# A vision tower with routed experts on one core: the shared weights' split and the first shared product inside the front, the first slot's weights asked for before the row lists, and a tail in another order

## The chip, the cores and the metric

The kernel runs on one core of one Trainium2 chip. The metric is the device time in microseconds of one execution; the median of three runs before the change is 479.15 us (477.42 to 479.25).

## What is computed

Eight images of 256 x 256 in three colours become one sequence of 256 tokens of 256 channels each (2048 tokens in all). Cut to what matters:

```
edge = |scharr_x(gray)|/2 + |scharr_y(gray)|/2             # the tokeniser
h = layernorm(edge + long_convolution(edge) + edge * D)     # by a Fourier transform
logits = relu(h @ Wr1 + br1) @ Wr2 + br2                   # router, 8 experts
gates = softmax(logits); the best 2 per token, reweighted
out = silu(h @ Ws1 + bs1) @ Ws2 + bs2                      # shared expert, 256 -> 1024 -> 256
out += sum over the 2 chosen experts of w * (silu(h @ We1[e] + be1[e]) @ We2[e] + be2[e])
result = layernorm(h + out)
```

All of it is in float32; a product is made of three float32r matmuls (high by high, high by low, low by high), for which weights, tokens and hidden values are each split into a high and a low part.

## The kernel before, in words

Each engine runs a list of instructions written out by hand, with waits on semaphores; nothing is scheduled by a planner. There are two blocks, `front` and `experts`, and all engines meet between them.

`front` treats the images in four pairs: gray values, stencil matmuls, the convolution by Fourier matmuls, moments, normalisation (ACT), transposition of the normalised rows `hln` to `xT` (PE into PSUM, ACT copies out), the router's hidden layer (`hidden`, `relu`) and `logits`. SP writes the normalised rows to `rows_d` in DRAM and loads the shared weights `raw1`, `raw2` long before they are used. DVE does moments and scales, POOL (GpSimd) sums the products of the convolution.

`experts` works in units of 256 tokens: four shared units (u = 0 to 3), then 24 slots of routed tokens (full ones of 256, half ones of 128 rows), then the last four shared units. For a unit PE does a first product `g1` (L1086 for whole units, L1079 and L1081 for half ones), ACT the silu into `scratch` (L969), ACT or POOL the high part of it (L975, L904), DVE the low part (`h1l`, L1200), and PE the second product `g2` (L1101). A slot's weights are loaded by SP once the slot's expert is known (`s_pos`), split by ACT (`w1h`, L940; `w2h`, L946) and DVE (`w1l`, L1171; `w2l`, L1176); its rows are gathered from `rows_d` by POOL (L910), transposed by PE (L1115) and split (`xh`, `xl`). Two weight versions and two x tiles are kept in turn.

Between the first shared units DVE also does the whole routing, a chain of small steps (`step` waits for its own result): softmax, the two best, ranks by PE, positions, two 0/1 tables that PE multiplies into the inverse list (L1136), then `sources` (which row each slot takes, L1348; the gathers wait for it) and `slot_e` (which expert, L1364; the loads wait for it), in this order. The shared W1 is split in four parts at the block's start (L1007, L1251), W2 later (L946 and L1176), and `h1l(2, ...)` and `give(0)` stand before the sources.

In the tail the slots' results come back from DRAM in eight pieces, `mix(b)` adds them with their gates to `acc` (L1399), `give` and `last_y` (L1209, L1407) add the shared units, `moments` (L1383, L1387), `deviation` (ACT, L1037), `scale` (L1416, L1418) and `normalise` (L1042 on ACT, L1424 on DVE) finish the batches, and SP stores them (L882). Batches of tiles are 0 to 7, 8 to 11, 12 and 13, 14 and 15.

Of the kernel before, what the change touches and what calls it, by code (L numbers as in the profile page):

```python
# [22 lines left out]
P = 128  # L23
# [60 lines left out]

def front(nc, A, keep):
# [13 lines left out]
    with ExitStack() as ctx:  # L99
# [9 lines left out]
        gray = sb("gray", [P, 2, LH, 4, M + 2], F32R)  # L109
# [9 lines left out]
        stencil = sb("stencil", [P, 2, 2, 3, P], F32R)  # L119
        seam = sb("seam", [18, 2, 2, P], F32R)  # L120
        seam_split = sb("seam_split", [18, 3, 2])
        half_abs = sb("half_abs", [P, 2, 2, W2])
# [5 lines left out]
        far = sb("far", [P, MP, NB])  # L128
# [4 lines left out]
        prod = sb("prod", [P, 3, 2, 2, W2])  # L133

# [13 lines left out]
        r1T = scratch[0:R1, :]  # L148
# [32 lines left out]
        HID = [bank[4], bank[5], bank[6], bank[4]]  # L181
# [127 lines left out]
        def _(act):  # L309
# [44 lines left out]

            def relu(g):
# [81 lines left out]
        @block.tensor  # L437
        def _(pe):
# [79 lines left out]
            def hidden(g):  # L518

                if g == 0:  # L520
                    pe.wait_ge(s_early, 96)
                    pe.wait_ge(s_prod, 6 * PAIRS)
                elif g == 3:
                    pe.wait_ge(keep["s_relu"], 1)
# [4 lines left out]
                mm.then_inc(s_r1, 1)  # L529

# [50 lines left out]
            hidden(1)  # L581
            transposes(2)
# [3 lines left out]
            logits(1)  # L586
            logits(2)
            transposes(3)
            hidden(3)
            logits(3)  # L590

        @block.vector
        def _(dve):
# [114 lines left out]
            scale(2)  # L708
            moments(3)
            scale(3)  # L710


def experts(nc, A, keep, out):
# [19 lines left out]
    def version(u):  # L733
        return 0 if u < FIRST else min(u - FIRST + 1, SLOTS + 1)

# [19 lines left out]
    with ExitStack() as ctx:  # L755
# [6 lines left out]
        b1T = sb("b1T", [P, (E + 1) * IC])  # L762
# [4 lines left out]
        w1_hi, w1_lo = sb("w1_hi", [P, 2, 2, I], F32R), sb("w1_lo", [P, 2, 2, I], F32R)  # L767
        w2_hi, w2_lo = sb("w2_hi", [P, 2, IC, M], F32R), sb("w2_lo", [P, 2, IC, M], F32R)
        x_split = sb("x_split", [P, 2, 2, 2, T], F32R)
# [40 lines left out]
        s_b1t, s_b1c = sem("s_b1t"), sem("s_b1c")  # L810
# [8 lines left out]
        s_w1h, s_w1l, s_w2h, s_w2l = sem("s_w1h"), sem("s_w1l"), sem("s_w2h"), sem("s_w2l")  # L819
        s_xs = [sem("s_xs0"), sem("s_xs1")]  # L820
        s_xt, s_xh, s_xl = sem("s_xt2"), sem("s_xh"), sem("s_xl")
        s_bias = sem("s_bias")
        s_part_h, s_part_l = sem("s_part_h"), sem("s_part_l")
        s_g1, s_sum, s_silu, s_g2 = sem("s_g1"), sem("s_sum"), sem("s_silu"), sem("s_g2")
# [17 lines left out]
        BATCHES = ((0, 4), (4, 6), (6, 7), (7, 8))  # L842
# [5 lines left out]
        def _(sp):  # L848
            def load_w1(v, e):
                if v >= 2:  # L850
                    sp.wait_ge(s_w1l, v - 1)
                else:
                    sp.wait_ge(s_inverse, 1)
                sp.dma_start(raw1[v % 2], A["W1"][e]).then_inc(s_raw1[v % 2], 16)

            def load_w2(v, e):
                if v >= 2:
                    sp.wait_ge(s_w2l, v - 1)
                else:
                    sp.wait_ge(s_inverse, 1)  # L860
                sp.dma_start(raw2[v % 2], A["W2"][e]).then_inc(s_raw2[v % 2], 16)
# [19 lines left out]
            def store(t0, t1):  # L881
                sp.dma_start(out[t0 // 2:t1 // 2].rearrange("b (h p) m -> p (b h) m", p=P), acc[:, t0:t1, :]  # L882
                             ).then_inc(s_out, 16)

            for n, (b0, b1) in enumerate(BATCHES):
# [4 lines left out]
                store(2 * b0, 2 * b1)  # L890
# [44 lines left out]
        def _(act):  # L935
            def w1h(v):
                act.wait_ge(s_raw1[v % 2], 16 * (v // 2) + 16)
                if v >= 2:
                    act.wait_ge(s_g1, PAIRS1 * (v + FIRST - 2))
                act.activation(w1_hi[:, v % 2], raw1[v % 2], ACT.Copy).then_inc(s_w1h, 1)  # L940

            def w2h(v):
                act.wait_ge(s_raw2[v % 2], 16 * (v // 2) + 16)
# [599 lines left out]
```

## Time and profile before

| | us |
|---|---|
| runs: median (lowest, highest) | 479.15 (477.42, 479.25) |
| profiled execution | 476.34 |
| its span, first to last instruction | 474.5 |
| PE busy | 439.3 (93%) |
| DVE, ACT, POOL busy | 352.5, 313.4, 234.1 |
| start of `experts` (first ACT instruction) | 118.64 |
| first slot's first product | 170.95 |
| mean granted clock of PE | 0.986 |

PE, DVE, ACT, POOL and SP are the engines; an instruction is named by its line in the kernel, and out<-in are tiles. A busy PE is not a PE at its peak, since matmuls overlap. An idle engine costs only where the end of the kernel waits for it, so the table says where to look and not what a change is worth.

### The profile page before, as it was taken

To read this page: it belongs to the slowest core of one execution; us is meant where nothing else is said; L and a number is where in the kernel's file an instruction comes from. 1 tells how busy PE (TensorE), PEld (TensorE's weight loads), DVE (VectorE), ACT (ScalarE), POOL (GpSimd) and SP (SyncE) were. 2 spreads that over 40 slices of the span, in tenths; PEclk is the share of its full clock that TensorE was granted. 3 is DMA by queue.
4 is the path that set the end of the run, shared out by engine and by line. 5 is a ranking of instruction groups with operands and counts; after the bars stand their busy time and mean duration, and the time that the engine had idled before them with its cause. 6 is when DMAs were issued, how large, how long until landed. Compare 5 with 4: busy or idle time off the path is not lost.

```text
span 474.5 us, 9042 instructions
## 1 busy us (share of the span) xinstructions
PE 439.3 (93%) x3414; PEld 399.2 (84%) x3414; DVE 352.5 (74%) x486; ACT 313.4 (66%) x578; POOL 234.1 (49%) x162
## 2 busy tenths in 40 slices
PE   2889999987799999999999999999999999999993
PEld 1766557433799999999999999999999999999993
DVE  4853965730899679788778888878888888767887
ACT  6863223333974478687867868786876878675492
POOL 3021799740000436486967858686785867231000
PEclk9999999998799999999999999999999999999998
DMA  8354421111000497478657757865775777115505
GB/s 285 101 158 145 158 125 44 46 44 44 1 2 2 147 363 278 165 257 305 238 214 258 275 200 242 302 233 207 286 244 200 273 268 259 46 42 179 189 1 177
DMA packets 28209, 83.08 MB, mean 175 GB/s; under 512 B 3509, under 2 KB 18430, under 8 KB 21382
## 3 DMA queue, kind: packets, MB, share of 16 engines
q1 hardware_dynamic: 23990, 71.49, 43.3%
q0 software_dynamic: 3744, 10.23, 5.9%
q10 hardware_dynamic: 432, 0.79, 0.6%
q8 instruction: 27, 0.44, 0.4%
q14 instruction: 16, 0.13, 0.1%
HBM read 72.78 MB, written 9.31 MB: 173 GB/s over the span
## 4 chain that ended last, share of the span: by engine, by line
PE 64%; DVE 7%; issue 1%; ACT 1%; POOL 1%; DVEq 0%; ACTq 0%; POOLq 0%
PE psum L1101 30%; PE psum L1086 25%; PE psum L1079 4%; PE psum L1081 3%; PE psum L1115 2%; DVE h_lo L1200 1%; POOL h_hi L904 1%; DVE hrow L1399 1%; DVE stats L1383 1%; DVE w_lo L1251 1%; DVE w_lo L1176 0%; DVE w_lo L1171 0%; ACT scratch L969 0%; DVE x_split L1186 0%; ACT L1037 0%
## 5 line engine op out<-in xcount | busy, mean ns | idle before, releaser
L1086 PE MATMUL psum<-x_split,w_hi 128*128 128x256 f32 x736 | 120.8, 287 | 6.8 <-DVE w_lo L1251 3.0
L1101 PE MATMUL psum<-w_hi,h_hi 128*128 128x256 f32 x440 | 126.7, 288 | 0.3 <-DVE h_lo L1200 0.3
L1101 PE MATMUL psum<-w_lo,h_hi 128*128 128x256 f32 x440 | 124.5, 283 | 0.0
L1101 PE MATMUL psum<-w_hi,h_lo 128*128 128x256 f32 x440 | 124.5, 283 | 0.0
L1086 PEld LDWEIGHTS psum<-x_split,w_hi 128*128 128x128 f32 x736 | 102.9, 195 | 8.5 <-DVE w_lo L1171 5.0
L910 POOL DMA_INDIRECT xs<-rows_d,sources x39 | 60.1, 1541 | 56.0 <-DVE sources L1348 38.8
L1200 DVE TENSOR_TENSOR h_lo<-scratch,h_hi 128x1024 fp32r<-128x1024 f32 (+1 forms) x64 | 68.2, 1069 | 25.8 <-POOL h_hi L904 19.9
L1101 PEld LDWEIGHTS psum<-w_hi,h_hi 128*128 128x128 f32 x440 | 84.4, 192 | 0.4 <-issue 0.4
L1101 PEld LDWEIGHTS psum<-w_lo,h_hi 128*128 128x128 f32 x440 | 84.5, 192 | 0.0
L1101 PEld LDWEIGHTS psum<-w_hi,h_lo 128*128 128x128 f32 x440 | 84.4, 192 | 0.0
L917 POOL DMA_INDIRECT ys_d<-y,places x39 | 71.0, 1821 | 16.4 <-DVE y L1216 8.2
L1086 PE MATMUL psum<-x_split,w_lo 128*128 128x256 f32 x368 | 74.8, 285 | 0.0
L1086 PEld LDWEIGHTS psum<-x_split,w_lo 128*128 128x128 f32 x368 | 58.1, 194 | 0.0
L969 ACT ACTIVATE scratch<-psum,b_now 128x256 f32<-128x256 f32 x120 | 48.4, 477 | 8.7 <-PE psum L1086 8.7
L904 POOL CAST h_hi<-scratch 128x512 fp32r<-128x512 f32 x30 | 32.3, 1105 | 24.3 <-ACT scratch L969 24.3
L969 ACT ACTIVATE scratch<-psum,b1T 128x256 f32<-128x256 f32 x64 | 26.6, 466 | 24.9 <-PE psum L1086 16.9
L946 ACT ACTIVATE w_hi<-raw 128x2048 fp32r<-128x2048 f32 x13 | 24.9, 1916 | 23.7 <-PE psum L1101 23.7
L975 ACT ACTIVATE h_hi<-scratch 128x512 fp32r<-128x512 f32 x62 | 38.1, 651 | 1.0
L946 ACT ACTIVATE w_hi<-odd 128x2048 fp32r<-128x2048 f32 x13 | 24.9, 1916 | 19.5 <-PE psum L1101 19.0
L455 PE MATMUL psum<-gray,stencil 128*128 128x512 f32 x126 | 31.9, 406 | 2.2 <-ACT half_abs L334 2.1
L1079 PE MATMUL psum<-x_split,w_hi 128*128 128x256 f32 x144 | 32.3, 306 | 1.1 <-DVE w_lo L1171 0.8
L900 POOL CAST h_hi<-scratch 128x512 fp32r<-128x512 f32 x9 | 16.0, 1776 | 35.0 <-ACT scratch L969 35.0
(198 smaller groups left out, 754.3 us busy)
## 6 DMA issues: line engine op xcount, KB each, us to landing
raw<-in_W_dram SPq DMA_DIRECT2D x26, 1024.0 KB, 5.3
odd<-in_W_dram SPq DMA_DIRECT2D x26, 1024.0 KB, 5.1
image<-in_x_dram SPq DMA_DIRECT2D x6, 768.0 KB, 7.2
rows_d<-hrow SPq DMA_DIRECT2D x4, 512.0 KB, 2.9
raw<-ys_d SPq DMA_DIRECT2D x8, 256.0 KB, 4.3
odd<-ys_d SPq DMA_DIRECT2D x8, 256.0 KB, 6.4
image<-in_x_dram SPq DMA_DIRECT2D x4, 384.0 KB, 6.6
b_rows<-in_b_dram SPq DMA_DIRECT2D x1, 1152.0 KB
```

What stands on the lines that cost most here:

```text
L455: pe.matmul(EDGE[f], stencil[:, st, f, dx, :], gray[:, x, lh, b:b + 2, dx:dx + M], start=(st + x + dx == 0), stop=False)
L900: pool.tensor_copy(h1_hi[:, par, 0:4, 0:P], h1[:, 0:4, 0:P]).then_inc(s_hhi[0], 1)
L904: pool.tensor_copy(h1_hi[:, par, 2 * j:2 * j + 2, :], h1[:, 2 * j:2 * j + 2, :]).then_inc(s_hhi[0], 1)
L910: pool.indirect_dma_start(xs[:, u % 2, j, :], None, rows_d, bass.IndirectOffsetOnAxis(ap=sources[:, tile:tile + 1].bitcast(U32), axis=0)). ...
L917: pool.indirect_dma_start(ys_d, bass.IndirectOffsetOnAxis(ap=places[:, tile:tile + 1].bitcast(U32), axis=0), y[:, u % 2, j, :], None).then ...
L946: act.activation(w2_hi[:, v % 2], raw2[v % 2], ACT.Copy).then_inc(s_w2h, 1)
L969: ins = act.activation(h1[:, ic, 0:tokens(u)], src, ACT.Silu, bias=bias[:, ic:ic + 1])
L975: act.activation(h1_hi[:, u % 2, 2 * j:2 * j + 2, :], h1[:, 2 * j:2 * j + 2, :], ACT.Copy).then_inc(s_hhi[j // 2], 1)
L1079: pe.matmul(to, w1_hi[:, wpar, c, i], x_split[:, par, :, c, 0:P], start=(c == 0), stop=False)
L1086: mm = pe.matmul(to, w[:, wpar, c, i], x_split[:, par, part, c, :], start=(n == 0 and c == 0), stop=(n == 2 and c == 1))
L1101: mm = pe.matmul(RB[:, 0:M] if last and j else G2[par][:, j * M:(j + 1) * M], h[:, par, ic, j * P:(j + 1) * P], w[:, wpar, ic, :], start=( ...
L1200: dve.tensor_tensor(h1_lo[:, at[0], at[1], at[2]], h1[:, at[1], at[2]], h1_hi[:, at[0], at[1], at[2]].bitcast(F32), ALU.subtract).then_inc ...
```

## The change

Tiles move so that the shared weights' splits exist in `front`: `w1_0` (the former gray buffer), `w2_0`, `x_split` (the former stencil and seam tables) and `b1T` become common to both blocks, `half_abs` goes to `scratch`, `far` into `prod`, the router's `r1T` into the image buffer. In `front` ACT and DVE split W1, W2 and the first two x tiles, PE transposes b1 and makes unit 0's first product in four pieces between the last logits, and ACT makes its silu, into the PSUM banks 6, 5, 2, 3. `hidden(2)` takes bank 4.

In `experts` unit 0 starts with the rounding of its hidden values. The first half of `g2(0)` stands ahead of the ranks, the inverse in the middle of `g1(3)`. On DVE the slots' experts come before `give(0)` and the sources, `h1l(2, ...)` after them. Version 1 of the weights goes to the buffers of the shared ones (`raw_of`), so that its loads wait for the experts alone. In the tail the last batch is split in two, `mix(3)`, `mix(7)` and `mix(4)` move ahead of roundings, and moments 0 to 7 are one group.

```diff
 # front, ACT
             copy_xt(1)
+            split_w1()
+            split_x(0)
+            split_x(1)
             deviation(2)
...
             relu(1)
+            act.wait_ge(s_b1t, 1)
+            act.activation(b1T[:], BT, ACT.Copy).then_inc(s_b1c, 1)
             copy_xt(2)
+            split_w2()
             relu(2)
...
             copy_xt(3)
+            act.wait_ge(s_b1c, 1)
+            first_silu(0, 0)
+            first_silu(1, 1)
             relu(3)
+            first_silu(2, 2)
+            first_silu(3, 3)
 # front, PE
             hidden(1)
+            pe.transpose(BT, keep["b1_in"][:], IDENT[0:(E + 1) * IC, 0:(E + 1) * IC]).then_inc(s_b1t, 1)
...
             logits(1)
+            first_product(0)
             logits(2)
+            first_product(1)
             transposes(3)
+            first_product(2)
             hidden(3)
+            first_product(3)
             logits(3)
+            def first_product(j):
+                if j == 0:
+                    pe.wait_ge(keep["s_w1l"], 1)
+                    pe.wait_ge(s_xl, 1)
+                    pe.wait_ge(s_b1c, 1)
+                elif j == 1:
+                    pe.wait_ge(keep["s_relu"], 2)
+                else:
+                    pe.wait_ge(s_ln, PAIRS)
...
 # front, DVE
             scale(2)
+            dve.wait_ge(keep["s_w1h"], 1)
+            dve.tensor_tensor(first.w1[1], keep["raw1"][:], first.w1[0].bitcast(F32), ALU.subtract).then_inc(keep["s_w1l"], 1)
+            for u in range(2):
...
             scale(3)
+            dve.wait_ge(keep["s_w2h"], 1)
+            dve.tensor_tensor(first.w2[1], keep["raw2"][:], first.w2[0].bitcast(F32), ALU.subtract).then_inc(keep["s_w2l"], 1)
 # experts, SP
             def load_w1(v, e):
-                if v >= 2:
-                    sp.wait_ge(s_w1l, v - 1)
+                if v == 1:
+                    sp.wait_ge(s_w1l, 1)
+                elif v == 2:
+                    sp.wait_ge(s_inverse, 1)
                 else:
-                    sp.wait_ge(s_inverse, 1)
...
 # experts, ACT
-            xh(0)
...
+            hi(0, range(PAIRS1))
             act.wait_ge(s_ro, SOFT)
             act.activation(logit[:], logit[:], ACT.Exp).then_inc(s_soft, 1)
-            xh(1)
-            act.wait_ge(s_b1t, 1)
-            act.activation(b1T[:], XB[:, 0:(E + 1) * IC], ACT.Copy).then_inc(s_b1c, 1)
-            w2h(0)
-            act.wait_ge(s_b1c, 1)
-            shared_unit(0)
+            xh(2)
+            shared_unit(1)
 # experts, PE
-            g1(0)
+            g1(1)
+            g2(0, (0,))
...
+            g2(0, (1,))
+            g1(2)
+            g2(1)
+            g1(3, (0, 1))
...
+            mm.then_inc(s_inverse, 1)
+            g1(3, (2, 3))
+            g2(2)
 # experts, DVE: the logit steps, then
+            h1l(0, 0)
+            h1l(0, 1)
             dve.wait_ge(s_soft, 1)
...
-            w2l(0)
-            h1l(0, 0)
...
-            h1l(0, 1)
             xl(2)
...
-            h1l(2, 0)
-            h1l(2, 1)
-            dve.wait_ge(keep["s_rows_d"], 16 * PAIRS)
-            give(0)
...
             dve.tensor_copy(slot_e[:], slot_f[:]).then_inc(s_pos, 1)
+            dve.wait_ge(keep["s_rows_d"], 16 * PAIRS)
+            give(0)
+            dve.wait_ge(s_inverse, 1)
...
+            dve.tensor_tensor(sources[:], source_f[:], wrap_f[:], ALU.add).then_inc(s_source, 1)
+            h1l(2, 0)
+            h1l(2, 1)
             give(1)
 # tail
-        BATCHES = ((0, 4), (4, 6), (6, 7), (7, 8))
+        BATCHES = ((0, 8), (8, 12), (12, 14), (14, 15), (15, 16))
...
             mix(2)
+            mix(3)
             h1l(LAST + 2, 0)
-            mix(3)
             h1l(LAST + 2, 1)
-            moments(0, 1, 2, 3)
+            moments(*range(0, 8))
             give(LAST + 1)
-            moments(4, 5, 6, 7)
             mix(6)
+            mix(7)
             h1l(UNITS - 1, 0)
-            mix(7)
+            mix(4)
+            h1l(UNITS - 1, 1)
             scale(0)
-            h1l(UNITS - 1, 1)
-            mix(4)
...
             scale(3)
             normalise(3)
+            scale(4)
+            normalise(4)
```

## Rows read from the trace of the kernel before

**Rows 1.** The page, part 4: the chain that ended last, by engine.

```profile
PE 64%; DVE 7%; issue 1%; ACT 1%; POOL 1%; DVEq 0%; ACTq 0%; POOLq 0%
```

**Rows 2.** Chain of waits in order of time: start, length, what.

```profile
142.82 5.76 PE psum L1086 x48
```

**Rows 3.** PE's timeline: start, length, instructions, in brackets the idle before and its releaser.

```profile
111.00 1.09 PE L515 MATMUL psum<-small,hrow 128*128 128x128 f32 x8 [1.46 <-ACT hrow L346]
112.92 3.59 PE L527 MATMUL psum<-xT,wr 128*64 128x512 f32 x4 [0.83 <-ACT xT L353]
117.28 1.06 PE L534 MATMUL psum<-wr,scratch 64*128 64x8 f32 x8 [0.77 <-ACT scratch L357]
...
121.92 1.20 PE L1086 MATMUL psum<-x_split,w_hi 128*128 128x256 f32 x4 [3.00 <-DVE w_lo L1251]
...
170.95 0.71 PE L1086 MATMUL psum<-x_split,w_hi 128*128 128x256 f32 x4 [0.52 <-issue]
```

**Rows 4.** DVE's timeline, from the front's last moments to the slots' experts.

```profile
104.12 0.76 DVE L678 BATCH_NORM_STATS2 stats<-psum 128x6 f32<-128x256 f32 x2 [6.05 <-PE psum L504]
...
124.13 0.28 DVE L1255 TENSOR_REDUCE col<-logit 128x16 f32<-128x128 f32 x1
...
132.99 0.16 DVE L1280 COPY n_exp<-psum 128x8 f32<-128x8 f32 x1
...
152.25 2.35 DVE L1200 TENSOR_TENSOR h_lo<-scratch,h_hi 128x1024 fp32r<-128x1024 f32 x2
...
156.78 0.20 DVE L1348 TENSOR_TENSOR sources<-source_f,wrap_f 128x39 int32<-128x39 f32 x1
...
159.63 0.18 DVE L1364 CAST slot_e<-slot_f 128x24 int32<-128x24 f32 x1
```

**Rows 5.** Timelines of POOL and SP: first gather, first load of slot weights.

```profile
157.85 1.13 POOL L910 DMA_INDIRECT xs<-rows_d,sources  x1 [38.82 <-DVE sources L1348]
...
160.85 0.37 SPq L854 DMA_DIRECT2D odd<-in_W_dram  x1
```

**Rows 6.** The tail on DVE, then PE's stretch: length, busy, clock, DMA share, GB/s.

```profile
449.61 0.69 DVE L1209 TENSOR_TENSOR hrow<-psum,hrow 128x512 f32<-128x512 f32 x1 [1.24 <-PE psum L1101]
...
458.58 0.20 DVE L1416 RECIPROCAL rstd<-sd 128x8 f32<-128x8 f32 x1 [1.56 <-ACT sd L1037]
...
469.38 0.39 DVE L1407 TENSOR_TENSOR hrow<-psum,hrow 128x256 f32<-128x256 f32 x1
...
471.21 0.73 DVE L1424 TENSOR_SCALAR hrow<-hrow,rstd,shift 128x256 f32<-128x256 f32 x2
...
466.00:467.00 1.00, 0.84 (x8) 1.00 1.05 348
```

**Rows 7.** ACT's timeline, end of the front and start of the experts.

```profile
96.86 0.30 ACT L338 ACTIVATE sd<-mv,eps 128x4 f32<-128x4 f32 x1 [4.78 <-DVE mv L681]
...
107.70 0.68 ACT L357 ACTIVATE scratch<-psum,br 64x512 f32<-64x512 f32 x1 [5.57 <-PE psum L527]
...
118.64 0.63 ACT L956 ACTIVATE x_split<-xT 128x512 fp32r<-128x512 f32 x1 [1.40 <-PEq L99]
...
121.36 1.28 ACT L1010 ACT_TABLE_LOAD   x1
122.66 0.31 ACT L1010 ACTIVATE logit<-logit 128x128 f32<-128x128 f32 x1
...
123.50 1.90 ACT L946 ACTIVATE w_hi<-raw 128x2048 fp32r<-128x2048 f32 x1
...
126.71 0.84 ACT L969 ACTIVATE scratch<-psum,b1T 128x256 f32<-128x256 f32 x2
```

**Rows 8.** PE by stretch, columns as the last of rows 6.

```profile
112.00:114.00 2.00, 1.17 (x3) 0.73 0.73 244
```

**Rows 9.** Landing after issue: gathers (tile xs), then loads (tile raw), around 155 to 172.

```profile
DMA to landing us min/median/max: 7.1/7.6/8.1
...
DMA to landing us min/median/max: 10.2/11.7/13.3
```

More of the change, by code:

```diff
@@ L147, in front @@
         kq = xT[0:Q].rearrange("q a (b m) -> q (a b) m", m=M)
-        r1T = scratch[0:R1, :]
+        r1T = image[:].rearrange("p n c q m -> p (n c q m)")[0:R1, 6 * W2:6 * W2 + TOKENS]
+        first = First(keep)
+        h1 = scratch[:].rearrange("p (a t) -> p a t", t=T)
+        s_xh, s_xl, s_g1, s_silu, s_b1t, s_b1c = (keep[k] for k in ("s_xh", "s_xl", "s_g1", "s_silu", "s_b1t", "s_b1c"))
         s_image = [sem(f"s_image{i}") for i in range(NX)]
@@ L353, in copy_xt, with split_x, split_w1, split_w2 @@
                     act.activation(xT[:, c, g * W2:(g + 1) * W2], XT[g][c], ACT.Copy).then_inc(s_xtc, 1)
+            def split_x(u):
+                act.wait_ge(s_xtc, 2)
+                act.activation(first.x[:, u, 0], xT[:, :, u * T:(u + 1) * T], ACT.Copy).then_inc(s_xh, 1)
+            def split_w1():
+                act.wait_ge(keep["s_raw1"], 16)
+                act.activation(first.w1[0], keep["raw1"][:], ACT.Copy).then_inc(keep["s_w1h"], 1)
+            def split_w2():
+                act.wait_ge(keep["s_raw2"], 16)
+                act.activation(first.w2[0], keep["raw2"][:], ACT.Copy).then_inc(keep["s_w2h"], 1)
+            def first_silu(n, j):
+                act.wait_ge(s_g1, n + 1)
+                if n == 0:
+                    act.wait_ge(s_h, 2 * PAIRS)
+                for a in range(2):
+                    ic = 2 * j + a
+                    ins = act.activation(h1[:, ic, :], bank[FIRST_BANKS[j]][:, a * T:(a + 1) * T], ACT.Silu,
+                                         bias=b1T[:, E * IC + ic:E * IC + ic + 1])
+                ins.then_inc(s_silu, 1)
             def relu(g):
@@ L529, in hidden @@
                 mm.then_inc(s_r1, 1)
+            def first_product(j):
[7 more added lines that the diff above has]
+                    pe.wait_ge(s_ln, PAIRS)
+                for a in range(2):
+                    i = slice((2 * j + a) * P, (2 * j + a + 1) * P)
+                    for n, (w, part) in enumerate(((0, 0), (0, 1), (1, 0))):
+                        for c in range(2):
+                            mm = pe.matmul(bank[FIRST_BANKS[j]][:, a * T:(a + 1) * T], first.w1[w][:, c, i],
+                                           first.x[:, 0, part, c, :], start=(n == 0 and c == 0), stop=(n == 2 and c == 1))
+                mm.then_inc(s_g1, 1)
             def logits(g):
@@ L1040, in normalise @@
                 act.wait_ge(s_shift, n + 1)
[L1041 removed]
+                for t in range(*BATCHES[n]):
                     ins = act.activation(acc[:, t, :], acc[:, t, :], ACT.Identity, bias=shift[:, t:t + 1],
```

174 lines of the change are left out of this document (83 added, 91 removed).

## The prediction

> **What bounds the kernel now.** I read the page first: the chain of waits gives TensorE (PE) 64% of the span, the rest sits on short pieces of other engines [rows 1]. A shared unit or a full slot is two products of 48 matmuls, 5.76 us each [rows 2], back to back in the slots. So a microsecond saved in the slots' own engines is worth nothing; one saved where PE waits is worth one. The timelines of PE, ScalarE (ACT) and VectorE (DVE) show two such places. First, the passage from front to experts: PE idles in small pieces from 111 us on, and then 3.00 us at 121.92 for the low part of the shared weights [rows 3]; after that the routing on DVE runs until the slots' experts are known at 159.81 [rows 4], only then are the first slot's weights asked for (160.85 [rows 5]), and its first product starts at 170.95 [rows 3]. Second, the tail: PE's last matmul ends at about 466.85, but DVE adds the last tile only at 469.38 [rows 6]: it is late from waits it took earlier. Between 170.95 and the tail I move nothing.
>
> **The end of the front.** Times are on the clock of the profile before. The splits of W1 (1.9 us), of two x tiles (0.6 each) and of W2 (1.9) [rows 7] go on ACT into gaps of 4.78 and 5.57 us, 3.1 and 1.9 us of work: free. On DVE the low parts (2.3 + 1.2) lie in the gap of 6.05 us before 104.12 [rows 4], and W2's 2.3 after the last scale, at 109: free. The transposition of b1 (0.25) and its copy (0.2) lie in PE's and ACT's gaps, at most 0.2 late, ahead of a PE that is busy with convolved(3). The aliased buffers add no wait: each overwritten tile was read well before. If the covers fail, each costs its own length.
>
> PE from 107.6 (end of the hidden product, ACT's wait in [rows 7]): logits 1.06, first product 12/48 of 5.76 = 1.44, logits 1.06, product 1.44: 112.6 instead of a wait for hrow until 111.00 [rows 3]. Transposition 1.09, to 113.6; product 1.44, to 115.0; hidden(3), which took 3.59 at the low clock [rows 3, 8], taken at 1.8: 116.9; product and logits. On ACT behind the copy (114.3): a new load of the Silu table, 1.28, and four silus, 1.7 (two take 0.84), so relu(3) starts at 117.3 rather than 116.55, logits(3) end at 119.3, the last silus at 119.5. The experts begin at 119.8 instead of 118.64 [rows 7]: **+1.2**. Bounds: +0.7 (the silus overlap wholly) to +3.5 (hidden and products at the low clock).
>
> ACT's load at 121.36 starts as the splits end and its Exp follows 0.02 us after the 1.28 [rows 7]. The Trainium skill (ScalarE: Activation LUTs, What ACT_TABLE_LOAD costs) adds a drain of about 1.38 us to each switch of set; by that the experts would begin 1.4 later and the sum be 5.7. The row shows no drain, and I go by the row.
>
> **The routing.** DVE's four logit steps end at 121.0. ACT rounds the first unit's four pairs (0.54 each), loads the Exp table, ends Exp at 123.75; DVE meanwhile does the first h_lo pair (2.4), to 123.4. So the softmax goes on at 123.8, 124.13 before [rows 4]: here alone nothing is won. Picks at 129.0 (5.2 later, as before). PE has done g1(1) from 119.85 (5.76) and the first half of g2(0) (2.88) by 128.6, waits 0.4, and does the ranks (0.9 on the timeline) to 130.0. DVE copies the counts at 130.1 instead of 132.99 [rows 4], since W2's low part and h_lo (3.4) are gone. From there, without the second h_lo (1.1): 132.99 to 152.25 took 19.26, now 18.1, to 148.2. Then the slots' experts at once (156.98 to 159.81, 2.9): 151.1 instead of 159.81, **8.7 earlier**. Weights are asked for at 152.15 and 5.1 later there (ACT's wait for them ended at 165.94, 160.85 + 5.1). The sources come after: give 0.6, 1.35 for the sources: 153.05 instead of 156.98, 3.9 earlier. Then the two h_lo of unit 2 (2.35 [rows 4]): 155.4.
>
> The moved h_lo opens a stall. PE: g2(0) rest to 132.9, g1(2) from 133.2 (its x), g2(1) from 139.3, half of g1(3) to 148.0, the inverse's 32 small matmuls (1.2 on the timeline), other half to 152.1. Now g2(2) needs the h_lo of 155.4: **3.3 us idle**, new. Then 5.76: PE could transpose the first slot's rows at 161.2 and, after half of g2(3), 2.88, start its product at 164.6. The other branch agrees: silus of unit 3 (which need the same h_lo) end at 159.9, W1's high part 161.8, low part 164.05, x 164.6. Ideal gain at the slots' start: 170.95 - 164.65 = 6.3.
>
> What is late next is the gather. Two gathers of unit 4 would be issued at 153.9 and 155.4 to 156 (157.85 before [rows 5]), now behind 4 MB of weights asked for from 152.15 on; before, the first two went ahead of these loads. The gathers issued beside the loads took 7.1 to 8.1 us to land [rows 9]: 162.5 to 164.1 for the second; lower bound the ideal, 161.2. I take 162.7, 1.5 late: slots start at 166.15, **4.8 earlier**.
>
> DVE's h_lo of unit 2 runs just as the first gather's descriptors are made. The Trainium skill (SBUF — State Buffer, Who interferes with whom) holds that a DVE instruction with two SBUF inputs contends with GpSimd's reads; if that delays descriptors by one h_lo, 1.2 us, the estimate is 3.6 for this step and 5.9 in all.
>
> In the slots weights swap buffers (odd versions now where the shared ones were), but each waits for the same split as before, at the same distance: nothing, from 0 to a few tenths in all.
>
> **The tail.** DVE's waits of 1.24 at 449.61 and 1.56 at 458.58 [rows 6] are filled by mix(3) and mix(4) drawn ahead; 2.8 is more than the 469.38 - 466.95 = 2.4 by which the last tile's sum came late. So that sum starts when PE ends. Behind it 469.38 to 471.94, 2.56, stays, plus 0.35 for the split of the last batch (a second reciprocal and shift; tile by tile normalising costs half of 0.73 each). Its last store is half as large, at most 0.3 less. Gain 2.4 - 0.35 + 0.25: **2.3**, bounds 1.0 (half the waits filled) and 2.7.
>
> Sum: 4.8 + 2.3 = 7.1 us; the +1.2 of the front is inside the 4.8. The profiled execution took 476.34 us, 1.84 around a span of 474.5; it becomes 469.2. The median of the runs shown, 479.15, is 2.8 above it, and 479.15 - 7.1 = 472.05: I predict 472.0.
>
> **Rivals.**
> *Gathers land in time.* For it: the first gather enters only 1.75 us behind the first load (153.9 and 152.15); against it, the 4 MB that are then queued. Gain 6.3 + 2.3 = 8.6: 470.5. Chance 0.15.
> *The clock falls in the new stall.* The granted clock fell to its lower level (1.2 of 2.4 GHz) in 112:114, 0.73 mean [rows 8], behind three microseconds in which PE did little but 1.09 of transposes, and hidden(3) took 3.59. At 152.1 PE has 3.3 idle: if the clock falls, g2(2) takes some 2 us more (about 4 us at half rate, as in the stretch from 121.92 on [rows 3], where four matmuls took 1.20 instead of 0.64). The late gather hides 1.5 of that; the other 0.5 and a slow start of g1(1), 1.6 to 2, leave a gain of 4.5 to 5: 474.4. For it, that PE is wholly idle there; against it, that the front's own gaps, where it fell before, are filled. Chance 0.14.
> *The gathers wait out the weights.* Loads of the same window took 10.2 to 13.3 us [rows 9]. If the gathers queue so, 155.4 + 13 = 168.4, slots start at 171.8, 0.9 late: the sooner weights buy nothing and only 1.4 of the tail is left: 477.7. Against it: the gathers have their own queue and landed sooner than those loads. Chance 0.08.
> *Slower: the passage runs at the lower clock.* Place: from the first product (108.6) through the shared units to 152. Each microsecond at the lower level does half a microsecond of work, so the gain is gone once 14 of them lie on the path (7.1 x 2); 20 of them cost 10: 482. For it: the clock was low right here before; against: PE is now busy through most of it. Chance 0.04.
>
> **How the numbers follow.** Forecast 0.59 (469.8 to 473.8 by itself: bounds of gather, tail and spread of the runs, 477.42 to 479.25). With the rivals that are faster too, 0.88 lies below 476.8. A measurement of this kernel can tell 0.5%, 2.4 us, from no change: faster 0.87, within 0.08, slower 0.05. The range reaches from the timely gathers with a low run (8.6 and 1.7 below the median, 468.8) to the fallen clock with the gather at its late bound (474.4 and 1.4, 475.8); left out are the last two rivals and the ends.
>
> **What would show it.** Right: the experts' first instruction at 119.3 to 121; no wait for w_lo before g1(1) and PE at full clock there; slots' experts known at 150 to 152; a PE wait of 2 to 4 us before g2(2), ended by h_lo; the first slot's transposition waiting 0 to 3 us for rows; slots as long as before; last tile's sum at PE's end. Wrong: a slot's product before 164 or after 168; a second table load around relu(3); PE at the lower clock after 120; longer slots; the last sum still behind DVE's mixing.

## The result and the profile after

The changed kernel takes 464.77 us in the median of four runs (462.84 to 465.09), the kernel before, run beside it, 478.54 (477.42 to 479.25): a ratio of 0.9716, 95% interval 0.9696 to 0.9736. It is 13.8 us faster; 7.1 were predicted, and the time lies below the predicted range. The profiled execution took 465.02 us around a span of 463.2.

Cut the span where the prediction cut it, at the slots' first product and at the end of TensorE's (PE's) last matmul (its last start plus its 0.28 us). "Before, second profile" is a run that is told further down; it stands here because it changes the account.

| us | before, first profile | before, second profile | after |
|---|---|---|---|
| start to the slots' first product | 170.95 | 173.88 | 167.96 |
| slots and last units, to PE's end | 295.89 | 295.89 | 290.41 |
| tail behind PE | 7.69 | 7.69 | 4.82 |
| span | 474.5 | 477.5 | 463.2 |
| execution | 476.34 | 479.27 | 465.02 |

So the gain over the first profile is 3.0 + 5.5 + 2.9, over the second 5.9 + 5.5 + 2.9. The prediction had 4.8 + 0 + 2.3.

The page's part 4 after the change, the chain of waits by engine, against [rows 1]:

```profile
PE 49%; DVE 14%; issue 5%; DMA 3%; POOL 1%; ACT 1%; SPq 0%; DVEq 0%; POOLq 0%; ACTq 0%
```

The rest of PE's share is not idleness (PE is busy for 93% of the span, as before): the chain now runs through VectorE (DVE) in the routing and again in the sums behind 402 us.

PE's timeline after, for [rows 3] (start, length, instructions, in brackets the idle before and its releaser):

```profile
102.38 5.20 PE L557 MATMUL psum<-image,dft 128*128 128x512 f32 x8
107.51 1.93 PE L580 MATMUL psum<-xT,wr 128*64 128x512 f32 x4
109.37 1.05 PE L605 MATMUL psum<-wr,image 64*128 64x8 f32 x8
110.36 1.68 PE L598 MATMUL psum<-x_split,w 128*128 128x256 f32 x12
...
120.34 1.06 PE L605 MATMUL psum<-wr,image 64*128 64x8 f32 x8
121.86 4.39 PE L1167 MATMUL psum<-x_split,w 128*128 128x256 f32 x35 [0.47 <-PEq L113]
...
157.16 0.77 PE L1182 MATMUL psum<-w,h_hi 128*128 128x256 f32 x2 [3.30 <-DVE h_lo L1283]
...
164.72 0.66 PE L1196 MATMUL psum<-small,xs 128*128 128x128 f32 x4 [0.52 <-DMA xs<-rows_d,sources]
...
167.96 0.62 PE L1167 MATMUL psum<-x_split,w_hi 128*128 128x256 f32 x4
```

From 107.51 on PE goes through the end of the front without a wait worth showing; the 3.00 us for the low part of W1 are gone. The convolution's matmuls (102.38) took 5.20 us; in the first trace before the same eight took 3.70, in the second 5.38. The row at 121.86 is cut off where its view ends, at 126. The new stall of 3.30 us before unit 2's second product is there, and the first slot's rows kept PE only 0.52.

VectorE after, for [rows 4]: the softmax, the counts, the slots' experts, the sources, the moved low parts; then the last tile's sum and its normalising, for [rows 6].

```profile
125.54 0.29 DVE L1329 TENSOR_REDUCE col<-logit 128x16 f32<-128x128 f32 x1 [0.24 <-ACT logit L1100]
...
131.91 0.17 DVE L1352 COPY n_exp<-psum 128x8 f32<-128x8 f32 x1 [0.74 <-PE psum L1210]
...
152.65 0.18 DVE L1420 CAST slot_e<-slot_f 128x24 int32<-128x24 f32 x1
...
154.55 0.20 DVE L1434 TENSOR_TENSOR sources<-source_f,wrap_f 128x39 int32<-128x39 f32 x1
154.66 2.35 DVE L1283 TENSOR_TENSOR h_lo<-scratch,h_hi 128x1024 fp32r<-128x1024 f32 x2
...
458.41 0.42 DVE L1478 TENSOR_TENSOR hrow<-psum,hrow 128x256 f32<-128x256 f32 x1
...
460.50 0.41 DVE L1494 TENSOR_SCALAR hrow<-hrow,rstd,shift 128x256 f32<-128x256 f32 x1
```

PE's last matmul ends at 458.37, and the last sum starts at 458.41: nothing of DVE is late any more.

What the prediction had not looked at are the products of the slots. Products of 48 matmuls in the chain of waits of the kernel after (start, length, what); before, nearly all took 5.75 to 5.99, as in [rows 2]:

```profile
183.26 5.76 PE psum L1182 x48
193.11 5.46 PE psum L1182 x48
...
233.29 5.66 PE psum L1182 x48
...
274.28 5.46 PE psum L1182 x48
```

Some second products take 5.46, others 5.76, at full clock, with the same shapes. Taken from the starts of consecutive 128x256 matmuls, the median spacing was 120 ns everywhere before. After, it is 119 in first products with weight version 0, 113 with version 1, 114 in second products with version 0 and 120 with version 1. What these four have different is where in SBUF their two operands begin, by the order and the sizes of the tiles in the two kernels. In a first product the weights are the stationary operand and x the moving one, in a second product the hidden values are stationary and the weights moving. Before, the weights, the split x and the hidden values all begin at the same place modulo 1024 bytes. The change moved tiles into common buffers: the start of the moving operand less that of the stationary one, modulo 1024 bytes, is now +128, -64, -64 and 0, in the order of the spacings just given.

### The profile page after: what moved, and what is told of

The parts are those of the page before. It is cut to its first block, busy times and chain, and to the rows that moved or that the text cites. A ratio compares the mean times of both kernels' runs of the same rounds, so it can differ in the third digit from the quotient of the medians.

```text
span 463.2 us, 9043 instructions
## 1 busy us (share of the span) xinstructions
PE 432.9 (93%) x3414; PEld 392.3 (85%) x3414; DVE 355.0 (77%) x485; ACT 314.0 (68%) x577; POOL 236.3 (51%) x162
## 4 chain that ended last, share of the span: by engine, by line
PE 49%; DVE 14%; issue 5%; DMA 3%; POOL 1%; ACT 1%; SPq 0%; DVEq 0%; POOLq 0%; ACTq 0%
PE psum L1182 22%; PE psum L1167 18%; PE psum L1160 4%; PE psum L1162 2%; DVE hrow L1470 2%; DVE h_lo L1283 2%; PE psum L1196 2%; DMA xs<-rows_d,sources 2%; DVE stats L1454 1%; DMA raw<-ys_d 1%; DVE odd L1402 1%; DMA ys_d<-y,places 1%; POOL h_hi L999 1%; DVE w L1254 0%; ACT h_hi L1070 0%
## 5 line engine op out<-in xcount | busy, mean ns | idle before, releaser
L1182 PE MATMUL psum<-w,h_hi 128*128 128x256 f32 x464 | 83.4, 283 | 3.3 <-DVE h_lo L1283 3.3
L1182 PEld LDWEIGHTS psum<-w,h_hi 128*128 128x128 f32 x464 | 71.4, 191 | 3.7 <-issue 3.7
L1167 PE MATMUL psum<-x_split,w 128*128 128x256 f32 x576 | 71.4, 283 | 2.9 <-issue 1.6
L1167 PEld LDWEIGHTS psum<-x_split,w 128*128 128x128 f32 x576 | 69.2, 188 | 4.2 <-issue 2.4
L1182 PE MATMUL psum<-w,h_lo 128*128 128x256 f32 x232 | 64.9, 280 | 0.0
L1182 PE MATMUL psum<-w_hi,h_hi 128*128 128x256 f32 x208 | 59.7, 287 | 0.0
L1182 PE MATMUL psum<-w_hi,h_lo 128*128 128x256 f32 x208 | 58.8, 283 | 0.0
L1182 PE MATMUL psum<-w_lo,h_hi 128*128 128x256 f32 x208 | 58.8, 283 | 0.0
L1167 PE MATMUL psum<-x_split,w_hi 128*128 128x256 f32 x320 | 50.1, 279 | 1.7 <-issue 1.5
L1167 PEld LDWEIGHTS psum<-x_split,w_hi 128*128 128x128 f32 x320 | 42.6, 188 | 2.5 <-DVE w_lo L1254 1.3
```

Of the source, the lines that this page charges most:

```text
L1167: mm = pe.matmul(to, w[wpar][:, c, i], x_split[:, par, part, c, :], start=(n == 0 and c == 0), stop=(n == 2 and c == 1))
L1182: mm = pe.matmul(RB[:, 0:M] if last and j else G2[par][:, j * M:(j + 1) * M], h[:, par, ic, j * P:(j + 1) * P], w[wpar][:, ic, :], start=( ...
```

## Experiments

All ratios are against the kernel before, run beside each of them on the same chip (its medians there: 477.78 to 477.90 us). The changed kernel itself was not run again beside them: a difference to its 464.77 us of one or two microseconds, where the intervals of the two ratios touch, is not shown by the medians alone.

**Places of operands in the kernel before: a pad, nothing else.**

```diff
+        pad = sb("pad", [P, 16])          # 64 bytes per partition
         x_split = sb("x_split", [P, 2, 2, 2, T], F32R)
```

> The kernel before with one unused tile of 64 bytes per partition ahead of x_split and nothing else. Before, weights, x_split and hidden values all start at 32 modulo 128 bytes of their partition and every matmul of 256 columns starts 120 ns after the last. Theory A (address): a matmul whose stationary and moving operand start at the same place modulo 128 bytes takes 120 ns, one whose operands are 64 apart 113 to 114. Here both kinds of product become 64 apart (weights at 32, x_split and hidden values at 96), so the median distance falls to 113 to 114 in both, and with some 2060 such matmuls between the first slot and PE's end, at 6.2 ns each, the time falls by about 13 us: 465.5 (463.5 to 467.5). Rival B (the faster slots belong to the change's order of work and buffers): 120 ns everywhere and 478.5.

471.4 us (470.13 to 474.42), ratio 0.9859 [0.9799, 0.992]. A pad of 64 bytes that holds nothing brings 6.5 us. Spacing fell to 117 ns in first products (+64 bytes) and 114 in second ones (-64), and the slots from 295.89 to 289.75. Only part of what the matmuls won stays: from 172 us on the spacings up to 160 ns add up to 8.8 us less, the slots are 6.1 shorter, and PE's waits between 172 and 440 grew:

```profile
PE psum L1087 <- DVE w_lo L1172: 2.3, 2, 1.4
PE psum L1080 <- DVE w_lo L1172: 1.4, 2, 1.1
```

(us in total, times, longest; before: 0.9 and 0.8.) The predicted 465.5 was too low for that reason, and because the expected rule on places was too simple.

**Places in the changed kernel.** Two ways of padding it:

```diff
+        pad = sb("pad", [P, 16])
         odd = sb("odd", [P, 4 * I])                        # after_same
```

> The changed kernel with one unused tile of 64 bytes ahead of the tile odd, so that weights, x tiles and hidden values all start at 96 modulo 128 bytes. Theory A: all products run at 120 ns, PE's stretch from the first slot to its end grows from 290.1 to 295.9 us as before the change, and the time rises by 5.8: 470.6 (469.5 to 472). What is then left against the kernel before, about 8, is the change's own. Rival B: 464.8, unchanged.

466.75 us (465.85 to 469.32), ratio 0.9771 [0.9721, 0.9822]: spacings 119, 119, 119 and 120 (differences +128, -128, -128 and 0), slots 292.97. The slots are longer than in the changed kernel by 2.6 us and not by 5.8.

```diff
+                "pad0": sb("pad0", [P, 16]),
                 "x_split": sb("x_split", [P, 8 * T], F32R)}
...
+        pad1 = sb("pad1", [P, 16])
         h1_hi, h1_lo = sb("h1_hi", ...), sb("h1_lo", ...)  # after_apart
```

> The changed kernel with two unused tiles of 64 bytes, so that all weights start at 96 and x tiles and hidden values at 32 modulo 128 bytes. Theory A: every product at 113 to 114 ns, 7 us less than the changed kernel: 457.8 (456 to 460). Rival B: 464.8, unchanged.

464.2 us (462.95 to 466.0), ratio 0.9701 [0.965, 0.9752]: spacings 117, 114, 117 and 117, no measurable gain. In both the places change the spacing, but "any difference that is not a multiple of 128 is quick" is refuted: the differences here are, modulo 256 bytes, -64, -64, +64 and -64, and -64 gives 114 in one product and 117 in others.

**The tail alone, put into the kernel before** (batches split by tile, `mix(3)`, `mix(7)` and `mix(4)` ahead, moments 0 to 7 in one group, as in the change's diff).

> The kernel before with the change's tail alone (five batches, mix(3), mix(7), mix(4) ahead of roundings, one group of moments); no tile moves. If the tail is worth what was predicted, the last sum follows PE's end directly and the time falls by 2.3 to 2.7: 476.0. If the tail's gain of the trace came from something else (what the slots leave behind): less than 1, 478.

475.42 us (473.52 to 476.82, ten runs), ratio 0.9941 [0.9918, 0.9963]: 2.5 us won, with a tail behind PE of 4.7 us in its trace. The tail's term stands by itself.

**All operands back to one place.** Two pads put every pair at a difference of 0 modulo 1024 bytes again, with the whole change in:

```diff
+                "pad0": sb("pad0", [P, 224]),
                 "w2_0": sb("w2_0", [P, 2 * IC * M], F32R),
...
+        pad = sb("pad", [P, 240])
         odd = sb("odd", [P, 4 * I])
```

> The changed kernel with two pads (896 bytes between the version-0 buffers of W1 and W2, 960 bytes before the raw weights of version 1), so that stationary and moving operands of both products start at the same place modulo 1024 bytes in both versions, as they did in the kernel before. Theory A (the 5.8 us won inside the slots are won by where tiles happen to lie): all products go back to 120 ns from matmul to matmul, the slots from first product to TensorE's end take 295.5 to 296 us again instead of 290.4, and the time is 470.6, 5.8 above the changed kernel. Theory B (they are won by the sooner loads and the other buffers of version 1): slots stay at 290 to 291, time 464.8.

468.57 us (467.7 to 469.59), ratio 0.9799 [0.9767, 0.9831]. Spacing 120 ns everywhere, slots 294.79. Second products with version 1 and version 0 in its chain of waits, where the changed kernel had 5.76 and 5.46:

```profile
183.05 5.76 PE psum L1183 x48
192.93 5.76 PE psum L1183 x48
```

So 3.8 us of the change's time, and 4.4 of the 5.5 in the trace's slots, are the places of tiles and not what the change says it does; 1.1 us of shorter slots stay without an explanation.

**VectorE's order.** First only the low parts of unit 2 ahead of the sources again:

```diff
+            h1l(2, 0)
+            h1l(2, 1)
             dve.wait_ge(s_inverse, 1)
...
             dve.tensor_tensor(sources[:], ...).then_inc(s_source, 1)
-            h1l(2, 0)
-            h1l(2, 1)
```

> The changed kernel with the low parts of unit 2's hidden values (2.35 us of VectorE) ahead of the sources again, behind the slots' experts. Theory A (the first gather sets the slots' start as soon as TensorE's stall is shorter): TensorE's wait before the second product of unit 2 shrinks from 3.3 to 2.0 us, the gathers are issued 2.35 later (158.0 and 159.5) and land 7.5 later, at 167.0, so TensorE waits some 3 to 6 us there and the slots start 2 to 2.5 later: 467.1. Theory B (the stall and the lower clock behind it set the start, the gather has room): slots start 1.3 to 3 sooner, 462 to 463.5.

468.24 us (466.98 to 469.72), ratio 0.9793 [0.9756, 0.983]. The two waits in PE's timeline are the ones foretold by the first theory:

```profile
156.44 0.48 PE L1182 MATMUL psum<-w,h_hi 128*128 128x256 f32 x2 [1.98 <-DVE h_lo L1283]
167.37 1.01 PE L1196 MATMUL psum<-small,xs 128*128 128x128 f32 x4 [3.61 <-DMA xs<-rows_d,sources]
```

The slots start at 172.20 instead of 167.96, 4.2 later and not 2 to 2.5: the 3.61 us wait for rows is itself followed by matmuls at the lower clock (the transposes took 1.01 instead of 0.66). Moving the low parts behind the sources was right, stall and all.

Then the whole order of before, the slots' experts last:

```diff
+            h1l(2, 0); h1l(2, 1); give(0); <sources>
             <the slots' experts>
             dve.tensor_copy(slot_e[:], slot_f[:]).then_inc(s_pos, 1)
-            give(0); <sources>; h1l(2, 0); h1l(2, 1)
```

> The changed kernel with VectorE's order of before: low parts of unit 2, first give, sources, and the slots' experts last. Theory A (asking for the weights sooner buys little, because ScalarE splits the first slot's W1 only behind the silus of unit 3, which wait for the moved low parts): no stall before the second product of unit 2, clock stays up, gathers issued at about 155, loads at about 158.2 (4.3 later than in the changed kernel), W1 split 163.3 to 167.5 and the first slot's product at 167.6 instead of 168.0: time 464.5, within 1 us of the changed kernel. Theory B (the sooner loads carry the gain of the slots' start, as the prediction had it): product 4.3 later, 469.

465.98 us (465.51 to 466.27), ratio 0.9748 [0.9721, 0.9775], 1.2 us above the changed kernel. The slots' experts are known at 155.40 instead of 152.65, PE's stall before unit 2's second product is gone, the rows come early, and the weights are what is late:

```profile
158.13 0.66 PE L1196 MATMUL psum<-small,xs 128*128 128x128 f32 x4 [0.27 <-DMA xs<-rows_d,sources]
166.71 1.20 PE L1167 MATMUL psum<-x_split,w_hi 128*128 128x256 f32 x4 [5.14 <-DVE w_lo L1254]
```

The slots start at 166.71, 1.25 sooner than in the changed kernel's trace, but that is not the order's doing: this execution kept its clock in the convolution, the changed kernel's did not (5.20).

```profile
102.44 3.70 PE L557 MATMUL psum<-image,dft 128*128 128x512 f32 x8
```

Against after_same, whose trace kept it too and whose slots start at 166.37, the order of before starts them 0.34 later, and then at the lower clock, which fell in those 5.14 us (granted clock 0.55 in the stretch from 165 to 172). By the medians "first slot's weights sooner" is worth 1.2 us, by intervals that overlap, and not the better part of five. With the front's clock alike it may be worth more: the changed kernel's one run at a mean granted clock of 0.994 took 462.84, these four, at 0.991 to 0.993, 465.51 to 466.27. That part stays open.

**The disputed pace by itself.** A program of nothing but groups of 24 matmuls of the kernel's shape (three small ones between two groups), each group with another place of its two operands, and no other engine at work:

```diff
+            for n, (s, v) in enumerate(SCAN):              # s, v: bytes
+                for i in range(24):
+                    s0, v0 = s // 4 + 256 * (i % 2), v // 4 + 256 * (i % 2)
+                    pe.matmul(psum[:, 0, 0:256], still[:, s0:s0 + P], moving[:, v0:v0 + 256], ...)
```

> Computes nothing of the reference: 120 matmuls of 128x128 by 128x256 in float32r to warm up and then 111 groups of 24, each group with its own start of the stationary and of the moving operand in two tiles of SBUF: the stationary moved in steps of 32 bytes with the moving one fixed, the moving one with the stationary fixed, and both together at a distance of 0, +64 and -64 bytes (moving less stationary). Theory A (only the difference of the two places modulo 1024 counts): about 120 ns at 0, 117 at +64, 114 at -64, 119 at +128 and -128, 117 at +192 and -192, and the three series at constant distance are flat. Theory B (it is the absolute place, or the number of other engines' accesses beside it): no dependence on the difference, or series at constant distance that vary by more than 2 ns.

PE's timeline of it, one row a group (start, length, instructions): the stationary operand at 64, 256 and 320 bytes, the moving one fixed at 0.

```profile
30.67 2.98 PE L1583 MATMUL psum<-moving,still 128*128 128x256 f32 x24
...
49.61 3.12 PE L1583 MATMUL psum<-moving,still 128*128 128x256 f32 x24
...
55.99 2.98 PE L1583 MATMUL psum<-moving,still 128*128 128x256 f32 x24
```

Median spacing by the difference (moving less stationary), which repeats every 256 bytes in both series, to within 1 ns:

| difference, modulo 256 bytes | 0 | 32 | 64 | 96 | 128 | 160 | 192 (= -64) | 224 |
|---|---|---|---|---|---|---|---|---|
| stationary moved, ns | 120 | 118-119 | 118 | 119 | 119 | 117 | 113 | 117 |
| moving moved, ns | 120 | 117 | 118 | 118-119 | 119 | 119 | 113 | 117 |

Both moved together: 120 at every place for 0, 118 at every place for +64, but for -64 it is 113 at eight of the sixteen places and 118 at the other eight. The absolute place modulo 256 bytes does not tell which: with the moving operand at 0 bytes of its tile the group ran at 113, at 256, 512 and 768 bytes at 118; at 128 bytes it ran at 118, at 384, 640 and 896 at 113. So the difference decides, modulo 256 and not 1024 bytes, except at its best value, where either of two spacings came and these runs don't show what chooses; both theories were half right.

**The quickest difference for all four pairs** (four pads; moving 64 bytes below stationary, modulo 256). The expectation also names an absolute place, 96 modulo 256 bytes, as the quickest; the scan's sixteen places at -64 do not bear that out.

```diff
+                "pad0": sb("pad0", [P, 48]),
                 "w1_0": sb("w1_0", ...),
+                "pad1": sb("pad1", [P, 16]),
                 "w2_0": sb("w2_0", ...),
...
+        pad2 = sb("pad2", [P, 48])
         w2_hi, w2_lo = ...
+        pad3 = sb("pad3", [P, 16])
         h1_hi, h1_lo = ...
```

> The changed kernel with four pads, so that in both versions and both products the moving operand starts 64 bytes below the stationary one and at 96 modulo 256 bytes: the place that the scan found quickest (113 to 114 ns). Theory A (pace is set by the two places modulo 256 bytes, as in the scan, but a part of what it wins is given back in waits for VectorE's low parts, as with the 64-byte pad in the kernel before, where 8.8 us less of matmul time left 6.1 us of shorter slots): medians of 113 to 114 ns everywhere instead of 119, 113, 114 and 120, some 6.9 us less of matmul time in the slots, 3 to 5 of them kept, time 460 to 462. Theory B (VectorE and ScalarE already bound the slots of the changed kernel): waits for VectorE grow by all of it, time 464 to 465.

462.83 us (462.43 to 463.9, five runs), ratio 0.9676 [0.9655, 0.9698]: 1.9 us below the changed kernel, the lowest median here, though the two intervals touch; in its trace the slots took 287.41, 3.0 less than in the changed kernel's. Second products are at 113 to 114 ns with both versions, first products with version 1 too; with version 0 they stayed at 117, as the first product with the same difference in after_apart did. The scan had both spacings at -64; what chooses between them is open. PE's groups between 172 and 440 us, second products with version 1 (columns: busy, mean ns of one | idle before), after and then in this kernel:

```profile
L1182 PE MATMUL psum<-w_lo,h_hi 128*128 128x256 f32 x173 | 48.9, 283 | 0.0
L1182 PE MATMUL psum<-w_hi,h_lo 128*128 128x256 f32 x172 | 48.6, 283 | 0.0
```

```profile
L1184 PE MATMUL psum<-w_lo,h_hi 128*128 128x256 f32 x176 | 48.9, 278 | 0.0
L1184 PE MATMUL psum<-w_hi,h_lo 128*128 128x256 f32 x176 | 48.9, 278 | 0.0
```

**The first product out of the front again**, the splits left in it:

```diff
 # front: first_product(0..3) and first_silu(0..3) taken out
 # experts, PE
-            g1(1)
-            g2(0, (0,))
+            g1(0)
+            g1(1, (0, 1))
             <ranks>
-            g2(0, (1,))
+            g1(1, (2, 3))
+            g2(0)
 # experts, ACT: Exp first, then shared_unit(0); DVE: h1l(0, ...) behind the copy of the counts
```

> The changed kernel without the first product and its silu in the front: unit 0's product opens the experts again, its silus follow the Exp, its low parts stand behind VectorE's copy of the counts; the splits of W1, W2 and x stay in the front. Theory A (the slots' start hangs on VectorE's list, which begins when the front ends, and on the gathers, so the product in the front buys nothing there: it delays the list by about as much as it saves): experts start at 118 to 119, slots' experts known at 150.5 to 153, slots start within 1.5 us of 168.0, time 463.5 to 466.5. Theory B (TensorE's 5.8 us moved out of the passage are worth at least their difference to the later start, 2.7): time 467.5 or more.

468.22 us (465.11 to 468.59), ratio 0.9768 [0.9729, 0.9807]: 3.4 us slower than the changed kernel in the median, by intervals that touch; its slots start at 171.14, 3.2 later and not within 1.5, so the first theory falls. The size is near the second theory's, its reason is not. Stretches of the trace (length; busy time with instructions of PE, weight loads, DVE, ACT, POOL; granted clock; DMA share; GB/s), first without the product in the front, then the changed kernel:

```profile
110.00:115.00 5.00, 3.54 (x23) 3.15 (x23) 2.54 (x3) 3.23 (x7) 0.00 (x0) 0.77 0.20 68
115.00:120.00 5.00, 3.75 (x5) 0.74 (x4) 0.00 (x0) 1.03 (x2) 0.00 (x0) 0.54 0.11 37
120.00:125.00 5.00, 4.23 (x27) 4.17 (x28) 2.53 (x10) 3.57 (x6) 0.40 (x1) 0.80 0.01 3
125.00:130.00 5.00, 5.00 (x39) 5.00 (x38) 3.54 (x13) 4.56 (x11) 0.00 (x0) 0.86 0.00 0
```

```profile
110.00:115.00 5.00, 5.00 (x41) 4.83 (x41) 2.54 (x3) 2.28 (x6) 0.00 (x0) 1.00 0.27 92
115.00:120.00 5.00, 5.00 (x31) 3.47 (x30) 0.00 (x0) 4.86 (x10) 0.00 (x0) 1.00 0.05 16
120.00:125.00 5.00, 4.53 (x38) 4.33 (x37) 3.10 (x6) 4.49 (x8) 0.40 (x1) 1.00 0.00 0
125.00:130.00 5.00, 5.00 (x45) 5.00 (x44) 4.32 (x15) 4.89 (x10) 0.00 (x0) 1.00 0.00 0
```

Without the product PE idles in pieces, the clock falls, and the front ends no sooner although it has 48 matmuls less to do: PE's first product of the experts starts at 121.83, in the changed kernel at 121.86. So the product in the front cost no time there, and with it the granted clock stayed at 1.00; the four runs without it had mean granted clocks of 0.983 to 0.987, the changed kernel's 0.990 to 0.994. But the edit also puts unit 0's low parts (2.36 us) into DVE's routing, behind the counts:

```profile
132.95 0.17 DVE L1343 COPY n_exp<-psum 128x8 f32<-128x8 f32 x1 [3.99 <-PE psum L1202]
133.15 2.36 DVE L1276 TENSOR_TENSOR h_lo<-scratch,h_hi 128x1024 fp32r<-128x1024 f32 x2
```

The slots' experts are known 3.3 us later (155.95 instead of 152.65). The counts are copied 1.04 later, behind the same 72 matmuls at a partly lower clock; the other 2.3 are these low parts, which in the changed kernel lie in DVE's wait for the softmax. So most of this run's loss in the routing is DVE's list and not the clock.

**The kernel before, profiled once more.**

> The kernel before once more, for a second profile of it. Theory A (its profiled execution was a quick one: the clock was at its lower level for less of the end of the front than usual): slots start at 172 to 174.5 instead of 170.95, granted clock 0.982 or below, time about 478. Theory B (the start of the slots is the same in all executions and the difference lies elsewhere): 170.5 to 171.5.

479.27 us, slots from 173.88. The difference to the first profile lies in the clock from the last convolution to the first shared unit. Its stretches, then those of the first profile:

```profile
100.00:105.00 5.00, 4.86 (x20) 3.12 (x21) 0.00 (x0) 2.18 (x5) 0.51 (x1) 0.72 0.31 105
125.00:130.00 5.00, 5.00 (x28) 5.00 (x26) 4.66 (x14) 4.96 (x8) 0.00 (x0) 0.55 0.01 3
```

```profile
100.00:105.00 5.00, 4.91 (x23) 3.26 (x24) 0.76 (x2) 2.13 (x5) 0.48 (x1) 1.00 0.30 105
125.00:130.00 5.00, 5.00 (x40) 4.96 (x39) 4.48 (x16) 4.91 (x10) 0.00 (x0) 0.84 0.00 0
```

The granted clock over the whole span was 0.979 here and 0.986 in the first profile. Seven other runs of the kernel before had 0.979 to 0.982, at 477.14 to 479.54 us: the first profile was a quick one. The second was a long one, 1.4 us above the median of the eight runs taken beside it (477.90), so the 2.9 us between the two are more than a usual execution pays. All of them lie ahead of the slots, in the piece that the change rebuilds: 1.7 in the last convolution (5.38 us instead of 3.70), 0.9 in the transposes behind it (1.97 instead of 1.09), the rest behind these.

## Why the prediction was wrong, point by point

**The slots' own time: cost named nothing, measured 5.5 us.** This is the step that failed most. "In the slots weights swap buffers ... nothing, from 0 to a few tenths" looked at waits alone and held that a product is 5.76 us whatever buffers it reads [rows 2]. With all operands back in one place the time is 3.8 us higher and the slots 4.4 longer; the other 1.1 us are open. The prediction listed every moved tile and asked of none where it came to lie.

**From the first profile to the median.** The sum was made against 476.34 and taken off 479.15 as if the 2.8 us between them were spread over all. The second profile shows that such a difference lies ahead of the slots, as lower clock. The changed kernel's profile has the first part of it too, in the convolution, but keeps its clock behind it. So the start of the slots gained between 3.0 (against the first profile) and 5.9 (against the second); the medians leave 5.4 for it (13.8 less 5.5 and 2.9, an estimate), where 4.8 were predicted. That this is near is partly luck: the clock fell in the passage of both kernels, in other places and not in every execution, and the sum had a term for neither. That PE's busy passage would keep the clock up appeared only as an argument against a rival; it did from 110 to 130 us, but no run here shows by itself what that is worth.

**The end of the front, +1.2: measured +3.05** (118.64 to 121.69), outside its sign of 119.3 to 121. The working from the hidden product on holds: predicted from its end at 107.6 to the last logits' end at 119.3, measured from 109.37 (it starts at 107.51) to 121.40, 11.7 against 12.0. So the miss is 1.8 us ahead of it, most of it where the convolution's last matmuls ran at the lower clock (granted 0.50 from 102 to 105; 5.20 instead of 3.70 us). They did so in the second profile of the kernel before too, whose experts began at 121.24: against it the front grew by 0.45 only. In the traces in which that stretch kept its clock (the kernels with other pads, after_same and after_zero) the same eight matmuls took 3.70, the experts began at 120.22 and 120.57, and the slots' experts were known at 151.17 and 151.52: predicted 151.1. After_same's slots started at 166.37: predicted 166.15. After_zero's started at 167.81: there the clock stayed low behind the stall for longer (0.50 from 158 to 162).

**ACT's table load.** No drain stands in the rows, as the prediction took it:

```profile
116.22 1.28 ACT L393 ACT_TABLE_LOAD   x1
117.51 1.57 ACT L393 ACTIVATE scratch<-psum,b1T 128x256 f32<-128x256 f32 x4
118.95 0.68 ACT L399 ACTIVATE image<-psum,br 64x512 f32<-64x512 f32 x1
119.53 1.76 ACT L393 ACTIVATE scratch<-psum,b1T 128x256 f32<-128x256 f32 x4
```

The silu follows 0.01 us after the load's end. The Trainium skill (ScalarE: Activation LUTs, What ACT_TABLE_LOAD costs) gives 1.283 us and a drain of 1.38 on top; the first figure agrees, the second shows neither here nor at the two loads at 123.90 and 126.05, and the measurement decides.

**DVE's low parts in the front, called free.** Here they were not quite. GpSimd's (POOL's) sum beside them took 4.36 us, 2.34 in the trace before, and DVE's two x parts 3.45 for two:

```profile
98.13 2.28 DVE L786 TENSOR_TENSOR w<-raw,w 128x2048 fp32r<-128x2048 f32 x1
100.34 3.45 DVE L789 TENSOR_TENSOR x_split<-xT,x_split 128x512 fp32r<-128x512 f32 x2
```

```profile
98.27 4.36 POOL L310 TENSOR_TENSOR image<-image 128x1024 f32<-128x1024 f32 x1
```

The Trainium skill (SBUF — State Buffer, Who interferes with whom) has a DVE instruction with two SBUF inputs contend with GpSimd's reads; this row agrees. What it cost is small: the convolution that reads the sum began at 102.38, in the two traces before at 102.10 and 102.14. The prediction had weighed that rule at the gather, where no row shows a loss (the gathers' descriptors took 0.95 to 1.27 us, 1.13 in [rows 5]).

**The stall and the gathers.** Right: PE waits 3.30 us before unit 2's second product (3.3 predicted), for the moved low parts. The clock fell in it, as a rival had it at 0.14 (0.58 from 156 to 160), so PE was at the lower clock after 120, a sign the prediction had named against itself. Here it cost less than that rival said: the second product began at 157.16, and the first slot's rows, landed at 164.67, were still waited for. In after_zero the clock stayed low for longer, PE no longer waited for rows, and the slots started 1.4 later than after_same's. The gather was the last to come, as predicted, and took 7.48 us from its issue at 157.19 (7.1 to 8.1 were taken).

**Weights sooner.** The step's dates are right but for the front's delay (experts at 152.65; 151.17 and 151.52 in the two traces just named), its worth isn't: with the order of before, at a like clock in the front, the slots start only 0.34 later. ACT splits the first slot's W1 only behind unit 3's silus, at 161.58, and those wait for the low parts that were moved back to make room.

**The tail.** Right in place and size: the last sum starts at PE's end, and the gain is 2.9 us in the trace and 2.5 in the run of the tail alone, where 2.3 were predicted.

## What to carry to other kernels

Where matmuls bound a kernel, an edit that moves or resizes a tile can change the pace of every matmul that reads it: compare the start-to-start time of like matmuls by tile before calling a new buffer free. When the profiled execution lies under the median, look for the stretch in which a second profile differs before carrying a sum from one to the other. Before an experiment's loss is put down to the clock, look for what else the edit moved: the low parts here were more of it in the routing than the clock. And compare traces only where their clock is alike. A transfer that is asked for sooner gains no more than what is second in line allows.

## What the runs showed of the hardware

The spacing of 128x128 by 128x256 float32r matmuls at full clock was 113 to 120 ns, by where the stationary and the moving operand start relative to each other, with a period of 256 bytes in the scan and no other engine at work: 120 where they start alike, and 113 or 118 where the moving one starts 64 bytes lower, each at eight of the sixteen places at which both operands were moved. The Trainium skill (TensorE: Matmul & The Clock Gate, Back-to-back issue gap) puts the isolated gap of a matmul with 256 moving columns at 262 cycles, which at 2.4 GHz is 109 ns as an estimate; no median here came that low. Why the places matter was not shown, nor what chooses between the two spacings at -64.
